# Two-layer graph network: the next batch's degrees from a second, plain load of its adjacency rows

### What does this kernel compute?

```python
# B, N, D, H = 8, 2048, 256, 1024; everything float32
d = (adj.sum(-1) + 1e-5) ** -0.5
a = d[:, :, None] * adj * d[:, None, :]
x1 = layernorm(x + a @ (x @ w0) + bias0)
h = (eps * x1 + adj @ x1) @ w1 + b1
h = silu(h * rsqrt(mean(h * h) + 1e-6) * rms_w)
y = layernorm(x1 + h @ w2 + b2)
```

### Which lines change?

- The degrees of the next batch no longer come from the row tiles that are transposed. Each of its 16 tiles of 128 nodes is loaded a second time, one whole row of 8 KB per partition, into `sum_rows`, one buffer; ScalarE sums each in one activation. GpSimd then makes `dinv` alone. The matmul with `fold` is left for the first batch only.
- x is loaded in pairs of tiles into the places of `feat` that later hold the low parts, and is split in place there.
- `x1` keeps 8 tiles instead of 16, and the place of `agg` and of `feat` is no longer used by later row tiles: they alternate between `third` and `x1`.
- Row tiles are transposed at block 5 to block 8, where block 8 is block 0 of the next batch; before, all were transposed before it began, but for two. (The positions of before count blocks within a layer, those of after count blocks 0 to 8.)
- GpSimd takes the remainder of 18 units per batch, in all blocks, instead of 10 in the second layer.
- The first batch's row tiles have seven places instead of four.

```diff
-POOL_UNITS = ((), (0, 1, 2, 5), (0, 1, 7), (0, 1, 7))
+POOL_UNITS = ((1, 4, 7), (1, 3), (3,), (2, 5), (1, 3, 7), (2, 6), (2, 6), (1, 3, 6))
-SUM_AT = {(0, 7): [0], (1, 1): [1], (1, 2): [2], (1, 4): [3], (1, 5): [4], (1, 7): [5], (2, 1): [6], (2, 4): [7],
-          (2, 5): [8], (2, 7): [9], (3, 2): [10], (3, 3): [11], (3, 4): [12], (3, 6): [13], (3, 7): [14, 15]}
-T_AT = {(1, 1): [0, 1], (1, 2): [2], (1, 4): [3], (2, 0): [4], (2, 1): [5, 6], (2, 5): [7], (3, 0): [8, 9],
-        (3, 2): [10, 11]}
-LATE_T_AT = {(0, 7): [12], (1, 1): [13]}
+SUM_AT = {(1, 0): [0], (1, 2): [1], (1, 5): [2], (2, 0): [3], (2, 2): [4], (2, 5): [5], (3, 0): [6], (3, 3): [7],
+          (4, 0): [8], (4, 3): [9], (5, 0): [10], (5, 3): [11], (5, 6): [12], (6, 0): [13], (6, 3): [14], (6, 6): [15]}
+T_AT = {(5, 1): [0], (5, 2): [1], (5, 4): [2], (5, 5): [3], (6, 1): [4], (6, 2): [5], (6, 4): [6], (6, 5): [7],
+        (7, 1): [8], (7, 2): [9], (7, 4): [10], (7, 5): [11], (8, 1): [12], (8, 2): [13], (8, 5): [14], (8, 6): [15]}
+ROWS_AT = {(4, 6): [0], (5, 0): [1], (5, 2): [2], (5, 3): [3], (5, 5): [4], (5, 6): [5], (6, 2): [6], (6, 3): [7],
+           (6, 5): [8], (6, 6): [9], (7, 2): [10], (7, 3): [11], (7, 5): [12], (7, 6): [13], (8, 2): [14], (8, 3): [15]}
+X_PAIR_AT = {(7, 4): [0], (7, 5): [1], (7, 6): [2], (7, 7): [3], (8, 0): [4], (8, 1): [5], (8, 2): [6], (8, 3): [7]}
+X_FEAT_AT = {(7, 5): [0], (7, 6): [1], (7, 7): [2], (8, 0): [3], (8, 1): [4], (8, 2): [5], (8, 3): [6], (8, 4): [7]}
...
+        FIRST_PLACES = [3, 4, 5, 6, 0, 1, 2, 3, 4, 5, 6, 0, 1, 2, 0, 1]
+        LATER_PLACES = [THIRD, X1_PLACE] * (NT // 2)
...
+            def load_later(b, k):
+                if k == 0:
+                    load_rows(b + 1, k, False, (summed, (b + 1) * NT + 1))
+                elif k == 1:
+                    load_rows(b + 1, k, False, (feat_lo, (b + 1) * 2 * NT),
+                              *((x1_stored[h], (b + 1) * (NJ // 2) * 16) for h in range(2)))
+                else:
+                    load_rows(b + 1, k, False, (transposed, (b + 1) * NT + k - 1))
+            def load_for_sum(b, t):
+                rows = [adj_nodes[b + 1, t, q] for q in range(QUADS)]
...
+                for q in range(QUADS):
+                    sp.dma_start(sum_rows[QP * q:QP * (q + 1), :], rows[q]).then_inc(sum_rows_in, 16)
+            def load_x_pair(b, p, *waits):
...
+                    dst = feat_x[QP * q:QP * (q + 1), UT * p:UT * (p + 1), 1, :]
+                    sp.dma_start(dst, src[q]).then_inc(x_pair_in[p], 16)
...
+            def sum_nodes(b, t):
+                act.wait_ge(sum_rows_in, (b * NT + t + 1) * 16 * QUADS)
+                act.activation(sum_rows[:, :], sum_rows[:, :], ACT.Copy, accum_out=sums[:, t:t + 1])\
+                    .then_inc(node_summed, 1)
+            def split_x(b, t):
+                if t == 0:
+                    act.wait_ge(dinv_ready, b + 1)
+                act.wait_ge(x_pair_in[t // UT], (b + 1) * 16 * QUADS)
+                act.activation(feat[:, t, 0, :], feat_x[:, t, 1, :], ACT.Copy,
+                               scale=dinv[:, t:t + 1]).then_inc(feat_hi, 1)
...
             def invert(b):
-                pool.wait_ge(deg_ready, b + 1)
...
+                pool.wait_ge(node_summed, (b + 1) * NT)
+                pool.tensor_tensor(deg[:, :], sums[:, :], deg_eps[:, :], ALU.add).then_inc(deg_added, 1)
+                pool.wait_ge(summed, (b + 1) * NT + 1)
+                pool.wait_ge(deg_added, b + 1)
+                pool.tensor_tensor(dinv[:, :], deg[:, :], minus_half[:, :], ALU.pow).then_inc(dinv_ready, 1)
...
-                if not is_last:
-                    fold_sums(b + 1)
```

More of the change, by code:

```diff
@@ L157, in aggregate @@
         third = sb("third", [P, QUADS, CH])
[L158 removed]
+        x_in = third[:, 0:2, :].rearrange("p q (s d) -> p (q s) d", d=D)
         y_lo = third[:, 2, :].rearrange("p (s d) -> p s d", d=D)
         part = sb("part", [P, NT, QUADS])
+        sums = sb("sums", [P, NT])
         deg = sb("deg", [P, NT])
@@ L237, in units_before, with at_unit, ring_view, pool_splits @@
             return max(w for w in range(v - UNITS, v) if slot_of(w % UNITS) == slot_of(v)) + 1
-        def at_unit(layer, j, u):
+        def at_unit(c, u):
+            j = c % NJ
             return at[:, UT * u:UT * u + UT, j * CH:(j + 1) * CH]
[L242 to L247, removed]
+        def ring_view(ring, c, u):
+            return ring[:, slot_of(c * UPC + u), :].rearrange("p (t n) -> p t n", t=UT)
+        def pool_splits(c, u):
+            return u in POOL_UNITS[c]
         def pool_units(n):
-            return sum(pool_splits(v // LU, v % LU // UPC, v % UPC) for v in range(n))
+            return sum(pool_splits(v // UPC, v % UPC) for v in range(n))
         POOL_TOTAL = pool_units(UNITS)
@@ L277, in rows_here, with x_here @@
             if not first:
-                loads += FIRST_PLACES.count(s) + b * LATER_PLACES.count(s)
+                loads += FIRST_PLACES.count(s) + (b - 1) * LATER_PLACES.count(s)
             return rows_in[s], loads * 16 * QUADS
[L281 to L291, removed]
+        def x_here(b, t):
+            return x_loaded[t % XS], (b * (NT // XS) + t // XS + 1) * 16 * QUADS
         def rows_view(k, first):
@@ L296, in aggregate, with first_sums, scaled_at @@
         ACT_TILES = NT - len(DVE_SUMS)
-        def sums(b, k):
+        def first_sums(k):
             d = sum(n <= k for n in DVE_SUMS)
             if k in DVE_SUMS:
[L302 to L329, removed]
+                return dve_summed, d
+            return act_summed, k + 1 - d
+        def scaled_at(c, u):
             if c == NJ:
@@ L341, in scaled_at, with biased_at, normalised_at @@
             return out
-        def normalised_at(layer, j, u):
-            c = layer * NJ + j
+        def biased_at(c, u):
+            if c == NJ:
+                return [TPC * (c - 1) + i for i in {2: [0, 1], 3: [2, 3]}.get(u, [])]
+            if 1 <= c < NJ and u >= 4:
+                return [TPC * (c - 1) + u - 4]
+            return []
+        def normalised_at(c, u):
             if 2 <= c <= NJ and u == 1:
@@ L348, in normalised_at, with stored_at @@
             if c == NJ and u == 6:
+                return [NJ - 1]
+            return []
+        def stored_at(c, u):
+            if 2 <= c <= NJ and u == 2:
+                return [c - 2]
+            if c == NJ and u == 7:
                 return [NJ - 1]
@@ L371, in load_rows @@
                 for q in range(QUADS):
[L372 to L385, removed]
-                else:
-                    free = feat_lo, b * 2 * NT + t - XF + 1
+                    sp.dma_start(rows_view(k, first)[QP * q:QP * (q + 1), :, :], rows[q])\
+                        .then_inc(rows_in[place_of(k, first)], 16)
@@ new lines, in load_first @@
+            def load_first(k):
+                before = max((n for n in range(k) if place_of(n, True) == place_of(k, True)), default=None)
+                if before is None:
+                    load_rows(0, k, True)
+                else:
+                    load_rows(0, k, True, first_sums(before), (transposed, before + 1))
+            def load_later(b, k):
[6 more added lines that the diff above has]
+                    load_rows(b + 1, k, False, (transposed, (b + 1) * NT + k - 1))
@@ new lines, in load_for_sum @@
+            def load_for_sum(b, t):
+                rows = [adj_nodes[b + 1, t, q] for q in range(QUADS)]
+                if t:
+                    wait_all((node_summed, b * NT + t))
+                else:
+                    wait_all((w0_ready, 1))
+                for q in range(QUADS):
+                    sp.dma_start(sum_rows[QP * q:QP * (q + 1), :], rows[q]).then_inc(sum_rows_in, 16)
+            def load_x_pair(b, p, *waits):
+                src = [x_pairs[b, q][:, UT * p:UT * (p + 1), :] for q in range(QUADS)]
+                wait_all(*waits)
+                for q in range(QUADS):
+                    dst = feat_x[QP * q:QP * (q + 1), UT * p:UT * (p + 1), 1, :]
+                    sp.dma_start(dst, src[q]).then_inc(x_pair_in[p], 16)
@@ L404, in _ @@
             for k in range(NT):
[L405 to L409, removed]
+                load_first(k)
+                if k + 1 == FEATS_FREE:
+                    for p in range(PAIRS):
+                        s = FEAT_PLACE + p // 2
+                        used = max(n for n in range(NT) if FIRST_PLACES[n] == s)
+                        load_x_pair(0, p, (act_summed, used + 1), (transposed, used + 1))
@@ L463, in _, with sum_first @@
         def _(act):
-            def sum_rows(b, k, first):
+            def sum_first(k):
                 if k in DVE_SUMS:
                     return
-                act.wait_ge(*rows_here(b, k, first))
-                _, count = sums(b if first else b + 1, k)
-                if not (first and k == 0):
+                act.wait_ge(*rows_here(0, k, True))
+                _, count = first_sums(k)
+                if k:
```

(207 more changed lines are left out.)

313 lines of the change are left out of this document (103 added, 210 removed).

### What does the profiler show before the change?

How to read it: one execution, slowest core, us unless ns; L and a number is a source line. 1 busy time by engine, 2 the same in 40 slices (tenths; PEclk the granted TensorE clock), 3 DMA queues, 4 the chain that set the end, 5 groups by cost and what they waited for, 6 DMA issues and landing times. The chain is left out here.

```text
span 2807.2 us, 39373 instructions
## 1 busy us (share of the span) xinstructions
PE 2377.3 (85%) x10576; PEld 1938.7 (69%) x10576; DVE 2126.2 (76%) x3468; ACT 1657.5 (59%) x2997; POOL 914.4 (33%) x755
## 2 busy tenths in 40 slices
PE   0698798798799879979969879988898988898886
PEld 0586586587577767758758668776777777777775
DVE  4686587587678678658668768647899899888988
ACT  4447446546645654744654664437667677667664
POOL 0123112122212211312211322335565656555553
PEclk9999899899899989989989989999999999899998
DMA  9319417616714922931851671121122222112121
GB/s 206 85 53 219 113 38 185 162 39 143 184 56 97 219 64 62 229 95 54 194 143 36 161 185 41 70 98 53 60 71 80 73 76 90 60 63 86 60 90 45
DMA packets 164051, 290.30 MB, mean 103 GB/s; under 512 B 30976, under 2 KB 81664, under 8 KB 155648
## 3 DMA queue, kind: packets, MB, share of 16 engines
q1 hardware_dynamic: 159232, 254.40, 36.1%
q10 hardware_dynamic: 4608, 33.56, 3.1%
HBM read 220.73 MB, written 67.11 MB: 103 GB/s over the span
## 5 line engine op out<-in xcount | busy, mean ns | idle before, releaser
L850 PE MATMUL bank<-unit_hi,feat 128*128 128x512 f32 x2048 | 826.3, 403 | 115.5 <-POOL unit_lo L627 40.0
L505 ACT CAST unit_hi<-at 128x1024 fp32r<-128x1024 f32 x512 | 530.6, 1046 | 502.0 <-PE bank L852 474.9
L851 PE MATMUL bank<-unit_lo,feat 128*128 128x512 f32 x2048 | 817.4, 399 | 0.0
L852 PE MATMUL bank<-unit_hi,feat 128*128 128x512 f32 x2048 | 814.8, 398 | 0.0
L671 DVE TENSOR_TENSOR unit_lo<-at,unit_hi 128x1024 fp32r<-128x1024 f32 x432 | 532.3, 1239 | 252.1 <-ACT unit_hi L505 251.5
L850 PEld LDWEIGHTS bank<-unit_hi,feat 128*128 128x128 f32 x2048 | 396.3, 194 | 223.6 <-POOL unit_lo L627 49.8
L852 PEld LDWEIGHTS bank<-unit_hi,feat 128*128 128x128 f32 x2048 | 396.4, 194 | 86.1
L851 PEld LDWEIGHTS bank<-unit_lo,feat 128*128 128x128 f32 x2048 | 397.4, 194 | 80.3
L1252 PE MATMUL bank<-w2s,s_hi 128*128 128x512 f32 x1024 | 364.9, 400 | 8.4 <-DVE out L1130 8.4
L627 POOL TENSOR_TENSOR unit_lo<-at,unit_hi 128x1024 fp32r<-128x1024 f32 x80 | 193.1, 2426 | 450.4 <-ACT unit_hi L505 450.4
L1064 POOL TENSOR_TENSOR sum_sq<-sum_sq,sq 128x512 f32<-128x512 f32 x224 | 295.1, 1317 | 76.3 <-ACT sq L1032 51.1
(11 more groups left out here) (86 smaller groups left out, 3371.5 us busy)
## 6 DMA issues: line engine op xcount, KB each, us to landing
stage<-adj SPq DMA_DIRECT2D x312, 256.0 KB, 8.6
third<-x SPq DMA_DIRECT2D x1024, 32.0 KB, 1.7
agg_scratch<-agg ACTq DMA_DIRECT2D x32, 1024.0 KB, 9.8
agg_in<-agg_scratch SPq DMA_DIRECT2D x32, 1024.0 KB, 5.3
third<-adj SPq DMA_DIRECT2D x112, 256.0 KB, 5.9
x_scratch<-stage SPq DMA_DIRECT2D x32, 512.0 KB, 2.7
x_in<-x_scratch SPq DMA_DIRECT2D x32, 512.0 KB, 5.8
y<-out SPq DMA_DIRECT2D x128, 128.0 KB, 2.1
```

Source lines behind the costliest of these rows:

```text
L505: act.copy(ring_view(unit_hi, layer, j, u), at_unit(layer, j, u)).then_inc(hi_ready, 1)
L850: pe.matmul(out, f_hi, hi[:, tt, :], start=(t == 0), stop=False)
L851: pe.matmul(out, f_hi, lo[:, tt, :], start=False, stop=False)
L852: last = pe.matmul(out, f_lo, hi[:, tt, :], start=False, stop=(t == NT - 1))
```

### What were the times without the change?

| | before |
|---|---|
| time, median of 3 | 2806.66 us |
| profiled execution: time / span | 2808.99 us / 2807.2 us |
| PE busy | 2377.3 us (85%) |
| DVE busy | 2126.2 us (76%) |
| ACT busy | 1657.5 us (59%) |
| POOL busy | 914.4 us (33%) |
| DMA | 290.30 MB, mean 103 GB/s |

### What happened to the run time?

Slower: a run takes 27.2% more time than it did.

The changed kernel takes 3558.65 us (median of 4 runs, 3555.03 to 3564.30) against 2800.79 us before (4 runs): 1.2716 times as long, 95% interval 1.2659 to 1.2773, or 758 us more.

What follows compares the result with a forecast made beforehand. TensorE was taken to set the pace of the eight batches; a period of 209 us instead of 225.6 over seven seams saves 116 us, less about 10 for a fuller start, giving 2700 us, range 2610 to 2795.

Steps and rivals of the forecast that it cites:

- 43 us of loss per batch: In the eight batches, TensorE's 832 matmuls need about 183 us, but a batch takes 225.6 us; some 43 us are lost.
- 11 us of waiting for the degrees at the seam: Between batches, TensorE's degree matmul waits 11 us each time for ScalarE's sums of the last rows; the change removes this.
- the 209 us of the forecast: Predicted batch period with the change, instead of 225.6 us, over seven steps between batches: 116 us less.
- 16 us of stall per batch: Expected stall between a batch's first and last new row load, beside 10 us of other waits.
- fits in the mean: The second read's 43 us of DMA per batch, beside about 110 us now, fits the batch on average, not locally.
- the burst of row loads: Between first and last new row load: four column blocks, about 92 us, wanting 108 us of loads, seven sums included.
- its slower case: Second read no quicker than 252 GB/s, burst 125 us or more, period 230 us, about 2835 us; chance 0.11 slower by over 1%.
- 2.7 us per tile: DMA cost of the second row read, from the large-packet queue's 386 GB/s; 43 us per batch for 16.8 MB.
- The gain at the seam: Between batches: separately loaded degrees remove TensorE's wait, and the last transposes and x work overlap the next batch's first block.

### Why was the prediction wrong?

The forecast was 2700 us, 4% faster, and the kernel takes 3558.65 us, 27% slower. **The main cause:** the rows for the degrees go into a single buffer, and their loads stand in SyncE's queue at the step of the sum that needs them, behind waits for VectorE's work of the steps before. Two thirds of the loads are issued 6.5 to 18.4 us after the buffer is free, and each then takes another 6.9 us (median), while ScalarE, which works in order, stands still in front of the sum, and with it the units (rounded pieces of the adjacency matrix) that TensorE needs. ScalarE waited 1011.5 us for these loads, 9.1 us in each of 111 sums. Without them, all its summing kept, the kernel took 2806.26 us. With all of them, only put one place earlier in the same queue, it took 3018.51 us: the order alone cost 540 of the 758 us.

- **Where TensorE loses time before.** The prediction read 43 us of loss per batch (225.6 us against 183) and 11 us of waiting for the degrees at the seam, the step from one batch to the next. Nothing in the runs speaks against that reading: with the sum loads and the loads of x both left out, 2512 matmuls ran in 630 us at a clock of 0.96, and the period fell to 209.3 us. That this is the 209 us of the forecast is chance: the forecast had all the added loads in it, at 16 us of stall per batch, and this kernel has none of them.
- **The step that failed: the second read was costed as DMA time and nothing else.** The prediction added bytes over a rate, found that the load "fits in the mean", and took 16 us of stall per batch for the burst of row loads. It never asked at which moment SyncE can issue the load, what the queue waits for just ahead of it, and what ScalarE holds back meanwhile; its slower case had ScalarE and VectorE block in order, but only behind a full DMA. Without the loads ScalarE took 8.0 us on average from the end of one sum to the next; with them it took 14.6 us, over 105 pairs 694 us more, and the first sums of a batch waited 79 us. That makes 773 us, where 752 us came back. The proof that this is mostly waiting: with loads of 32 KB in place of 1 MB at the same places the kernel still took 3206.96 us. And the worst stretches were not only the burst: a first layer with the DMA engines 38% busy ran 224 matmuls in 88 us.
- **The rival that the prediction named was the wrong one.** Its slower case was a full DMA with a period of 230 us and 2835 us in all. The period came to 329.8 us with the DMA engines 57% busy. Bytes do cost something: 107 us where ScalarE issues the loads (3085.05 us against 2978.13 with 32 KB), 352 us where they also lengthen a round trip that is already too long (3558.65 against 3206.96).
- **The price of the bytes was too low.** 2.7 us per tile was taken from a queue that moves 386 GB/s. The queue of loads took 43.3% of 3553.2 us for 371.85 MB, and without sum loads 36.2% of 2804.2 us for 255.43 MB: 523 us for 116.4 MB, 222 GB/s, 4.7 us per tile. The queue of row loads before, at 251 GB/s or 4.2 us per tile, was the nearer row. In the prediction's own sum seven tiles in the burst at 2.0 us more are 14 us per batch and some 98 us over seven seams (an estimate): this alone would have made the forecast about 2800 us, no gain, and still far from 3558.65.
- **The burst was counted a little wrong.** From the first to the last row load the schedule has 29 units, about 83 us, and six sum loads; the prediction took four blocks, 92 us, and seven. By its own prices that is 104 us of loads in 83, a stall of 21 us and not 16. This too is small beside what was measured.
- **The gain at the seam was right in kind and lost in the change's second part.** The wait for the degree matmul is gone. But the new loads of x into the features' low places are issued late in the same queue, behind loads of row tiles that wait for VectorE's transposes (in the kernel without sum loads such a wait held it from 754.9 to 758.7 us, and sixteen of these loads went out only at 760.9). ScalarE waits for them in order: 167.4 us in all there, with the clock at 0.68 behind them. Without sum loads the kernel was no faster than before (2806.26 against 2799.35 us, one run each); with the loads of x left out too it took 2723.34 us. So these loads took back 83 us of what the seam gave.
- **The clock made it worse.** TensorE's granted clock was 0.944 of full speed over the span before and 0.868 after, since it now stops in front of many units; full speed is 2.4 GHz, the lower level 1.2 GHz, and stretches with stops show means of 0.66 to 0.82, between the two. This is a consequence of the waits: with the sum loads gone it was 0.951.

The Trainium skill, in "DMA: Bandwidth & Descriptors", section "Anatomy of one DMA — SWDGE (gpsimd) path", says that DMA engines do not wait on semaphores: the issuing sequencer does, before it dispatches. The trace agrees: a sum load whose buffer was free at 1144.7 us was issued at 1154.38, behind twelve loads of x that waited in SyncE for VectorE. The same section gives a fixed cost of about 2.0 us for a DMA, for another issuing path; with 32 KB in place of 1 MB per sum, the median here was 3.5 us from the first issue to the sum, of which 1.8 us were the issuing of four DMAs.

### What carries over to other kernels?

Before a load is costed in bytes, write down two moments: when its buffer is free, and when the issuing queue gets to it, behind every wait that stands before it in the program. A prefetch that stands at the step of its own consumer is none; with one buffer, the load has to be issued right behind the last reader, and the work between two readers has to be longer than issue plus landing. Here even the loads that were issued at once kept ScalarE waiting 3.6 us each, since 6.9 us from issue to sum is longer than the work between some of the sums. Where an in-order engine must take the data, look at what that engine holds back for the others, not at its busy share: ScalarE was 45% busy here and set the time.

### What was not expected of the hardware?

- The added loads of whole 8 KB rows took long for their packet size: 222 GB/s by their queue's packet time, against 386 GB/s for the stores in the queue beside it. In the changed kernel's trace their 8 KB packets took 567 ns on average, also in first layers where little else moved; the stores' 8 KB packets took 330 ns. It is not that one loads and the other stores: the loads of `agg_in`, in the same queue as the added ones, took 371 ns per 8 KB packet. The added loads are four DMAs of 32 partitions per tile, those of `agg_in` one DMA of 128 partitions. Whether this or the place of the rows in memory makes the difference was not tried. The page shows both kinds (KB each, median us from issue to landing):

```profile
sum_rows<-adj SPq DMA_DIRECT2D x448, 256.0 KB, 5.0
...
agg_in<-agg_scratch SPq DMA_DIRECT2D x32, 1024.0 KB, 5.3
```

- Issuing is not free for the engine that does it: with ScalarE issuing the sum loads, a group of four DMAs took 1.75 us of its queue, and with 32 KB per group instead of 1 MB the kernel still took 2978.13 us, 172 more than without the loads. Issuing is a part of that: the profile puts 154 us of ScalarE's idle time down to it, and none when SyncE issues the loads. Another 78.9 us are waits for a batch's first load, which SyncE still issued.
- VectorE's `unit_lo` of 128x1024 rose from 1239 ns on average before to 1342 ns with 144 instead of 80 such units on GpSimd and no sum loads, and to 1420 ns with the sum loads. What slows it was not isolated. In the changed kernel VectorE also stood waiting for `unit_hi` for 707.4 us.
